# Sixteen rows of the first weight tile moved to ScalarE's DMA queue, ahead of its quarters of x

## The chip, the cores and the metric

The kernel runs on all 8 cores of one Trainium2 chip; each core takes one sequence of the batch. The metric is the time on the device in microseconds of the slowest core. All arithmetic is in float32. The engines of a core are called here TensorE (PE), VectorE (DVE), ScalarE (ACT), GpSimd (POOL) and SyncE (SP); SP and ScalarE each have a DMA queue of their own in this kernel.

## The reference

One decoder layer: a state-space block (Mamba style) over 112 rows of width 1024, then a cross attention without projections, then a router with a bias mix. Only the beginning bears on the change:

```python
x = x + _L0_attn_ref(_layernorm(x, axis=-1), W_in, conv_w, ...)   # this block
x = x + _L0_xattn_ref(_layernorm(x, axis=-1), ctx_4096)
x = x + _L0_ffn_ref(_layernorm(x, axis=-1), router_weight, ...)

def _L0_attn_ref(hidden_states, W_in, conv_w, conv_b, W_x, W_dt, b_dt, A_log, D, W_out):
    proj = hidden_states @ W_in.T                 # (112, 1024) @ (1024, 4096)
    x, gate = (proj[..., :D_IN], proj[..., D_IN:])
    ...                                           # causal convolution over 4 rows, silu
    ssm = x @ W_x.T
    ...                                           # rms norms, step sizes, the scan
    return y @ W_out.T
```

## The kernel before

**The start.** x comes in four quarters of 256 columns (112 rows of 1 KB each) into `rows`: SP issues quarters 0 and 2 (L319), ScalarE's queue quarters 1 and 3 (L439). VectorE takes them in the order 0, 1, 2, 3 (L814, each after its own quarter), aggregates mean and variance (L818); ScalarE makes the reciprocal deviation from them (L428, L430); VectorE normalises four quarters (L829); TensorE turns them in eight pieces (L595), ScalarE copies the turned pieces to `xnT` (L435), and then TensorE can multiply. While nothing is there to multiply, TensorE runs twelve products on the identity (L717). Behind its two issues ScalarE loads its activation table (L440).

**The weights.** The input projection is cut in 32 tiles of 128 output channels. A tile is 128 partitions by 1024 values, 512 KB, and lies as 128 rows of 4 KB in memory. The first 16 are the x tiles, the next 16 the gate tiles. The tiles go through a ring of 11 buffers, `wr`; SP issues them in order behind its quarters of x, waiting for a free buffer from the twelfth on. Tile 0 alone comes in two halves of 512 columns (L309 and L310): the first raises the semaphore `first_weights`, the second the ordinary one of buffer 0. Tile 1 is one transfer (L312), then come the constants (L323, 176 KB), then tile 2 and the others (L312).

**TensorE.** For each x tile eight products of 128 by 128 weights with 112 columns (L619) are summed; each shows as two matmul instructions in the profile, 16 for a tile. Before the first product of tile 0 TensorE waits for `first_weights` (L612), before the fifth for the second half (L614); for every other tile it waits for the whole (L606). The results go to four PSUM buffers in turn. From the fifth tile on TensorE also waits until the convolution of the tile four before is done.

**Behind the x tiles.** ScalarE starts each tile's convolution (L453), VectorE adds the other three taps (L843), ScalarE applies silu (L449). The small projection `ssm` collects over all tiles (L633); VectorE copies its result when it is complete (L856). From there on come the step sizes, the broadcast of the state rows, the scan in 64 units on VectorE beside ScalarE (decays) and GpSimd, the output projection on TensorE, the attention and the router.

Of the kernel before, what the change touches and what calls it, by code (L numbers as in the profile page):

```python
# [51 lines left out]
USE = {what: n for n, what in enumerate(USES)}  # L52

CONTEXT_AT = 2 * NI
KV_ROWS = ((0, 112), (112, SC))

SSM_PARTS = ((0, 8), (8, 16))
# [49 lines left out]
def decoder_layer(nc, x, ctx, ctx_t, w_in, w_out, w_x, w_dt, consts, means, w_router, b_router, e_bias, out):  # L107
    bc_rows = nc.dram_tensor("bc_rows", (2 * NS, L), F32, kind="Internal").ap()
    kmean_row = nc.dram_tensor("kmean_row", (SK,), F32, kind="Internal").ap()
    with ExitStack() as stack:  # L110
        def sb(name, shape):
            return stack.enter_context(nc.sbuf_tensor(name, shape, F32))
# [4 lines left out]
        def sem(name):  # L117
            return stack.enter_context(nc.semaphore(name))
# [7 lines left out]
        wr = sb("wr", [P, SLOTS, NK * P])  # L126
# [75 lines left out]
        first_weights = sem("first_weights")  # L202
        w_in_sem = [sem(f"w_in{s}") for s in range(SLOTS)]
# [89 lines left out]
        def half(t, k):  # L293
            return t[:, k * HALF:(k + 1) * HALF]

        def quarter(t, k):
            return t[:, k * QUARTER:(k + 1) * QUARTER]
# [3 lines left out]
        @block.sync  # L301
        def _(sp):
            def load_tile(n):
                kind, t = USES[n]
                src = {"x": w_in[t], "gate": w_in[(NI + t) % (2 * NI)], "out": w_out[t % NI]}[kind]
                if n >= SLOTS:
                    sp.wait_ge(w_used, n - SLOTS + 1)
                if n == 0:
                    sp.dma_start(half(wr[:, 0, :], 0), half(src, 0)).then_inc(first_weights, 16)  # L309
                    sp.dma_start(half(wr[:, 0, :], 1), half(src, 1)).then_inc(w_in_sem[0], 16)  # L310
                else:
                    sp.dma_start(wr[:, n % SLOTS, :], src).then_inc(w_in_sem[n % SLOTS], 16)  # L312

            def load_states(s, first, end):
                part = bc_rows[s * NS + first:s * NS + end, :].rearrange("n t -> (n t)")
                return sp.dma_start(bc_all[:, s, first:end, :].rearrange("p n t -> p (n t)"), part.partition_broadcast(P))

            for p in (0, 2):
                sp.dma_start(quarter(rows, p), quarter(x, p)).then_inc(x_in[p], 16)  # L319
            for n in range(len(USES)):  # L320
                load_tile(n)
                if n == 1:
                    sp.dma_start(cst[:, :], consts).then_inc(const_in, 16)  # L323
                if n in SSM_LOAD:
                    part = SSM_LOAD.index(n)
                    tiles = slice(*SSM_PARTS[part])
                    sp.dma_start(wx[:, tiles, :], w_x[:, tiles, :]).then_inc(wx_in[part], 16)
                if n == NI:
                    sp.dma_start(mean_w[:, :], means).then_inc(mean_in, 16)
                    sp.dma_start(wdt[0:R, :], w_dt[0:R, :]).then_inc(wdt_in, 16)  # L330
                    sp.wait_ge(zeros_ready, 1)
                    sp.dma_start(wdt[R:R + 1, :], w_dt[R:R + 1, :]).then_inc(wdt_in, 16)
                if n == BC_AT:
                    sp.wait_ge(bc_ready, 1)
                    sp.dma_start(bc_rows, bc[R:SSM, :]).then_inc(bc_stored, 16)
                    sp.wait_ge(bc_stored, 16)
                    load_states(1, CHUNK, NU).then_inc(c1_in, 16)
                    load_states(0, NU, NS).then_inc(b2_in, 16)
                    load_states(1, NU, NS).then_inc(c2_in, 16)
                if n == CONTEXT_AT:  # L340
                    for first, end in KV_ROWS:
                        sp.dma_start(kv[first:end, :, :], ctx.rearrange("(c p) n -> p c n", p=SC)[first:end]).then_inc(kv_in, 16)
                    sp.dma_start(kT[:, :, :], ctx_t).then_inc(kT_in, 16)
                    sp.dma_start(rw[:, :, :], w_router).then_inc(rw_in, 16)
                    sp.dma_start(rb[:, :], b_router[0, :].partition_broadcast(P)).then_inc(rw_in, 16)
                    sp.dma_start(eb[:, :], e_bias).then_inc(eb_in, 16)
            sp.wait_ge(kmean_ready, 3)
            sp.dma_start(kmean_row.rearrange("(p c) -> p c", p=SC), kmean[:, :]).then_inc(kmean_stored, 16)
            sp.wait_ge(kmean_stored, 16)
            sp.dma_start(kmean_all[:, :], kmean_row.partition_broadcast(P)).then_inc(kmean_in, 16)  # L350
            sp.wait_ge(res_ready, 2)
            sp.dma_start(half(out, 0), half(res, 0)).then_inc(stored, 16)
            sp.wait_ge(res_ready, 4)
            sp.dma_start(quarter(out, 3), quarter(res, 3)).then_inc(stored, 16)
            sp.wait_ge(stored, 48)
# [68 lines left out]
        def _(act):  # L424
# [7 lines left out]
            def norm_columns(k):  # L432
                for p, (a, b) in enumerate(PIECES[k]):
                    act.wait_ge(xT_full, BEFORE[k] + p + 1)
                    act.copy(xnT[:, a:b, :], XNT[k][p][:, 0:(b - a) * L]  # L435
                             .rearrange("p (k t) -> p k t", k=b - a)).then_inc(xT_ready, 1)

            for p in (1, 3):
                act.dma_start(quarter(rows, p), quarter(x, p)).then_inc(x_in[p], 16)  # L439
            act.preload_act_table_set(LOG_EXP)  # L440
# [86 lines left out]
            def context_mean(c):  # L527
                if c == 0:
                    act.wait_ge(kv_in, 16 * len(KV_ROWS))
                    act.wait_ge(dt_ready, len(DT_PARTS))  # L530
# [61 lines left out]
        def _(pe):  # L592
# [11 lines left out]
            def weights(what):  # L604
                n = USE[what]
                pe.wait_ge(w_in_sem[n % SLOTS], 16 * (n // SLOTS + 1))  # L606
                return wr[:, n % SLOTS, :]

            def project(what, o, ks=range(NK)):
                if what == ("x", 0):  # L610
                    if ks[0] == 0:
                        pe.wait_ge(first_weights, 16)  # L612
                    if ks[0] == NK // 2:
                        pe.wait_ge(w_in_sem[0], 16)  # L614
                    w = wr[:, 0, :]
                else:
                    w = weights(what) if ks[0] == 0 else wr[:, USE[what] % SLOTS, :]
                for k in ks:
                    last = pe.matmul(o, lhsT=w[:, k * P:(k + 1) * P], rhs=xnT[:, k, :], start=(k == 0), stop=(k == NK - 1))  # L619
                if ks[-1] == NK - 1:  # L620
                    last.then_inc(w_used, 1)

            def x_tile(i, ks=range(NK)):
                if i >= 4 and ks[0] == 0:
                    pe.wait_ge(conv_step, (KC - 1) * (i - 3))
                project(("x", i), XB[i % 4][:, 0:L], ks)

            def ssm_tile(i):
                for part, (first, _) in enumerate(SSM_PARTS):
                    if i == first:  # L630
                        pe.wait_ge(wx_in[part], 16)
                pe.wait_ge(x_silu, i + 1)
                last = pe.matmul(YB[0:SSM, 0:L], lhsT=wx[:, i, :], rhs=xs[:, i, :], start=(i == 0), stop=(i == NI - 1))  # L633
                if i == NI - 1:
                    last.then_inc(ssm_full, 1)

            def gate_tile(t, ks=range(NK)):
                g, j = t // GT, t % GT
                if j == 0 and ks[0] == 0:
                    if g:  # L640
                        pe.wait_ge(dt_ready, g + 1)
                project(("gate", t), GATE_BANK[g][:, j * L:(j + 1) * L], ks)
# [429 lines left out]
```

## Time and profile before

| | |
|---|---|
| median of 3 runs | 177.47 us (177.38 to 178.16) |
| the profiled execution's own time | 177.93 us |
| its span, the slowest core (core 2) | 176.1 us |
| spans of the eight cores | 173.9 to 176.1 us |
| TensorE, VectorE busy on core 2 | 159.6 us (91%), 131.1 us (74%) |
| ScalarE, GpSimd busy on core 2 | 111.1 us (63%), 100.1 us (57%) |
| DMA of core 2 | 32.80 MB, mean 186 GB/s |

The span runs from a core's first to its last instruction; the time on the device is a little longer, here by 1.8 us. A landing is the time from the start of a DMA's issue to the moment at which its semaphore has its full count. The granted clock is given as a share of TensorE's full speed. Start times on different cores are each counted from that core's own first instruction.

### The profile page before, as it was taken

To read this page: it belongs to the slowest core of one execution; us is meant where nothing else is said; L and a number is where in the kernel's file an instruction comes from. 1 tells how busy PE (TensorE), PEld (TensorE's weight loads), DVE (VectorE), ACT (ScalarE), POOL (GpSimd) and SP (SyncE) were. 2 spreads that over 40 slices of the span, in tenths; PEclk is the share of its full clock that TensorE was granted. 3 is DMA by queue.
4 is the path that set the end of the run, shared out by engine and by line. 5 is a ranking of instruction groups with operands and counts; after the bars stand their busy time and mean duration, and the time that the engine had idled before them with its cause. 6 is when DMAs were issued, how large, how long until landed. Compare 5 with 4: busy or idle time off the path is not lost. (4 is left out here: it accounts for less than half of the span.)

```text
span 176.1 us, 3144 instructions; the slowest of 8 cores (173.9 to 176.1 us)
## 1 busy us (share of the span) xinstructions
PE 159.6 (91%) x1096; PEld 132.1 (75%) x1096; DVE 131.1 (74%) x189; ACT 111.1 (63%) x384; POOL 100.1 (57%) x65
## 2 busy tenths in 40 slices
PE   6979999998999989988699896999989899999982
PEld 6969999997999889978689864655727455457871
DVE  5634646543395899999999999999999976615763
ACT  2344233225488999999998999999977730122240
POOL 1000202202066988999799999899999769900000
PEclk9999999999957999999999999999999999999998
DMA  4899999999229999999969997465010000000003
GB/s 122 236 309 332 334 328 305 323 229 362 91 77 179 301 341 308 267 298 287 295 202 333 354 347 251 121 209 154 2 44 0 0 0 0 4 0 0 0 4 104
DMA packets 10263, 32.80 MB, mean 186 GB/s; under 512 B 1536, under 2 KB 2592, under 8 KB 10055
## 3 DMA queue, kind: packets, MB, share of 16 engines
q1 hardware_dynamic: 9864, 32.26, 59.6%
q10 hardware_dynamic: 384, 0.34, 0.6%
q8 instruction: 9, 0.15, 0.4%
q14 instruction: 6, 0.05, 0.2%
HBM read 32.13 MB, written 0.47 MB: 185 GB/s over the span
## 5 line engine op out<-in xcount | busy, mean ns | idle before, releaser
L411 POOL TENSOR_TENSOR h<-h,bc_all 128x896 f32<-128x896 f32 x31 | 64.4, 2095 | 8.0 <-DVE h L902 6.0
L902 DVE TENSOR_TENSOR_SCAN h<-decay,drv 128x896 f32<-128x896 f32 x30 | 60.0, 2011 | 1.9 <-ACT decay L514 1.4
L514 ACT ACTIVATE decay<-decay,a_neg 128x111 f32<-128x111 f32 x220 | 56.9, 352 | 1.1 <-DVE h L902 1.1
L619 PE MATMUL shared<-xnT,wr 128*128 128x112 f32 x256 | 34.0, 288 | 0.0
L619 PEld LDWEIGHTS shared<-xnT,wr 128*128 128x128 f32 x256 | 32.5, 205 | 0.2 <-issue 0.2
L595 PE MATMUL y<-ident,h 128*112 128x128 f32 x240 | 29.8, 273 | 1.0 <-POOL h L411 1.0
L619 PE MATMUL decay<-xnT,wr 128*128 128x112 f32 x256 | 29.4, 276 | 1.2 <-DMA wr<-w_in 1.2
L699 PE MATMUL shared<-wr,v 128*112 128x512 f32 x64 | 30.2, 594 | 0.0
L595 PEld LDWEIGHTS y<-ident,h 128*112 128x112 f32 x240 | 26.6, 134 | 4.8 <-POOL h L411 3.3
L619 PEld LDWEIGHTS decay<-xnT,wr 128*128 128x128 f32 x256 | 29.0, 192 | 1.3 <-DMA wr<-w_in 1.3
L843 DVE SCALAR_TENSOR_TENSOR xs<-decay,cst,xs 128x111 f32<-128x111 f32 (+2 forms) x48 | 15.8, 331 | 14.3 <-ACT xs L453 13.2
L370 POOL TENSOR_TENSOR xd<-xs,cst 128x448 f32<-128x448 f32 x4 | 3.7, 933 | 38.3 <-ACT xs L449 38.3
L891 DVE TENSOR_TENSOR drv<-u,bc_all 128x896 f32<-128x896 f32 x22 | 23.4, 1068 | 0.0
L398 POOL TENSOR_TENSOR drv<-u_pool,bc_all 128x896 f32<-128x896 f32 x9 | 18.9, 2104 | 0.9 <-DVE bc_all L931 0.9
L453 ACT ACTIVATE xs<-decay,cst 128x112 f32<-128x112 f32 x16 | 7.1, 443 | 18.5 <-PE decay L619 18.5
L699 PEld LDWEIGHTS shared<-wr,v 128*112 128x112 f32 x64 | 10.1, 177 | 8.3 <-issue 7.9
L514 ACT ACTIVATE decay<-dt,a_neg 128x111 f32<-128x111 f32 x36 | 11.7, 369 | 0.0
L421 POOL TENSOR_TENSOR kT<-kT,kmean_all 128x375 f32<-128x375 f32 x8 | 8.4, 1088 | 0.0
L717 PE MATMUL y<-ident 128*128 128x128 f32 x34 | 6.8, 384 | 1.6 <-POOL ident L363 1.6
L384 POOL TENSOR_TENSOR u_pool<-dt,xs 128x448 f32<-128x448 f32 (+1 forms) x5 | 4.9, 976 | 5.8 <-DVE dt L867 5.8
L510 ACT COPY decay<-dt 128x112 f32<-128x112 f32 x18 | 5.0, 276 | 4.2 <-DVE h L902 3.0
L717 PEld LDWEIGHTS y<-ident 128*128 128x128 f32 x34 | 6.4, 290 | 1.6 <-POOL ident L363 1.6
(140 smaller groups left out, 156.6 us busy)
## 6 DMA issues: line engine op xcount, KB each, us to landing
wr<-w_in SPq DMA_DIRECT2D x31, 512.0 KB, 14.8
wr<-w_out SPq DMA_DIRECT2D x16, 512.0 KB, 13.4
kT<-ctx_t SPq DMA_DIRECT2D x1, 1500.0 KB, 23.2
kv<-ctx SPq DMA_DIRECT2D x1, 1344.0 KB
bc_all<-bc_rows SPq DMA_DIRECT2D x2, 448.0 KB, 7.5
wx<-w_x SPq DMA_DIRECT2D x2, 384.0 KB, 17.4
wr<-w_in SPq DMA_DIRECT2D x2, 256.0 KB, 6.3
wdt<-w_dt SPq DMA_DIRECT2D x1, 512.0 KB
```

Of the source, the lines that this page charges most:

```text
L398: pool.tensor_tensor(drv[:, q % DRIVES, :, :], by_tile(q, u_pool[:, tile // GT % 2, :, :]), by_state(q, 0), ALU.mult).then_inc(pool_drive, 1)
L411: pool.tensor_tensor(hc, hc, by_state(q, 1), ALU.mult).then_inc(hc_done, 1)
L421: pool.tensor_tensor(keys, keys, kmean_all[:, :].rearrange("q (p c) -> q c p", p=SC), ALU.add).then_inc(kT_centred, 1)
L453: act.activation(xs[:, i, :], XB[i % 4][:, 0:L], ACT.Identity, bias=cb[:, i:i + 1], scale=cw[:, i, KC - 1:KC]).then_inc(conv_started, 1)
L514: ins = act.activation(decay[q % DECAYS][:, r, 1:L], src, ACT.Exp, scale=a_neg[:, tile, n0 + r:n0 + r + 1])
L595: return pe.matmul(o, lhsT=i, rhs=ident[0:k, 0:k], start=start, stop=stop, is_transpose=True)
L619: last = pe.matmul(o, lhsT=w[:, k * P:(k + 1) * P], rhs=xnT[:, k, :], start=(k == 0), stop=(k == NK - 1))
L699: last = pe.matmul(OUT[k][0:L, :], lhsT=v[:, t, :], rhs=w[:, k * HALF:(k + 1) * HALF], start=(t == 0), stop=(t == NI - 1))
L717: pe.matmul(o[:, 0:P], lhsT=ident[:, :], rhs=ident[:, :], start=True, stop=True)
L843: dve.scalar_tensor_tensor(xs[:, i, back:L], XB[i % 4][:, 0:L - back], cw[:, i, KC - 1 - back:KC - back], xs[:, i, back:L], ALU.mult, ALU. ...
L891: dve.tensor_tensor(drv[:, q % DRIVES, :, :], by_tile(q, u), by_state(q, 0), ALU.mult).then_inc(drive_done, 1)
L902: dve.tensor_tensor_scan(o, D[q % DECAYS][:, 0:RUNS * L], drv[:, q % DRIVES, :, :].rearrange("p r t -> p (r t)"), 0.0, ALU.mult, ALU.add). ...
```

## The change

Rows 0 to 15 of tile 0 are no longer loaded by SP's two halves but by one transfer of ScalarE's queue, of full width (16 rows of 4 KB, 64 KB), which is issued ahead of ScalarE's quarters of x. SP's two halves keep rows 16 to 127. The new transfer raises `first_weights` as well, and TensorE waits for a count of 32 instead of 16 ahead of its first product with tile 0. Nothing else changes.

```diff
+HEAD_ROWS = 16
...
                 if n == 0:
-                    sp.dma_start(half(wr[:, 0, :], 0), half(src, 0)).then_inc(first_weights, 16)
-                    sp.dma_start(half(wr[:, 0, :], 1), half(src, 1)).then_inc(w_in_sem[0], 16)
+                    sp.dma_start(half(wr[HEAD_ROWS:, 0, :], 0), half(src[HEAD_ROWS:], 0)).then_inc(first_weights, 16)
+                    sp.dma_start(half(wr[HEAD_ROWS:, 0, :], 1), half(src[HEAD_ROWS:], 1)).then_inc(w_in_sem[0], 16)
...
+            act.dma_start(wr[0:HEAD_ROWS, 0, :], w_in[0, 0:HEAD_ROWS, :]).then_inc(first_weights, 16)
             for p in (1, 3):
                 act.dma_start(quarter(rows, p), quarter(x, p)).then_inc(x_in[p], 16)
...
                     if ks[0] == 0:
-                        pe.wait_ge(first_weights, 16)
+                        pe.wait_ge(first_weights, 32)
```

## Rows read from the trace of the kernel before

**Rows 1.** Spans of cores 1, 2, 4 and 7, with their mean granted clock.

```profile
core 1: 175.8 us, clock 0.976
core 2: 176.1 us, clock 0.977
...
core 4: 175.4 us, clock 0.986
...
core 7: 174.3 us, clock 0.982
```

**Rows 2.** First piece of the chain that ended last, core 2: start, length.

```profile
134.89 1.45 DVE h L902
```

**Rows 3.** Core 2 in order of time: start, length, instruction, count, idle before.

```profile
0.75 0.90 ACTq L439 DMA_DIRECT2D rows<-x  x2
...
1.65 0.42 SPq L309 DMA_DIRECT2D wr<-w_in  x1
1.68 1.28 ACT L440 ACT_TABLE_LOAD   x1 [1.68 <-PEq L1065]
...
3.54 7.05 SPq L312 DMA_DIRECT2D wr<-w_in  x10
3.63 0.43 DVE L814 BATCH_NORM_STATS2 stats<-rows 112x6 f32<-112x256 f32 x1 [0.39 <-DMA rows<-x]
4.40 1.11 DVE L814 BATCH_NORM_STATS2 stats<-rows 112x6 f32<-112x256 f32 x3 [0.35 <-DMA rows<-x]
...
8.16 3.79 PE L619 MATMUL decay<-xnT,wr 128*128 128x112 f32 x32
...
13.11 13.09 PE L619 MATMUL decay<-xnT,wr 128*128 128x112 f32 x115 [1.16 <-DMA wr<-w_in]
```

**Rows 4.** Landings, core 2: ScalarE's quarters (1, 3); half 0; tile 2.

```profile
DMA to landing us min/median/max: 3.6/3.7/3.9
...
DMA to landing us min/median/max: 6.1/6.1/6.1
...
DMA to landing us min/median/max: 9.5/9.5/9.5
```

**Rows 5.** TensorE in order of time: two rows core 1, two core 4, one core 7.

```profile
8.44 3.74 PE L619 MATMUL decay<-xnT,wr 128*128 128x112 f32 x32
12.75 7.51 PE L619 MATMUL decay<-xnT,wr 128*128 128x112 f32 x65 [0.58 <-DMA wr<-w_in]
...
8.53 3.74 PE L619 MATMUL decay<-xnT,wr 128*128 128x112 f32 x32
12.99 7.17 PE L619 MATMUL decay<-xnT,wr 128*128 128x112 f32 x62 [0.72 <-DMA wr<-w_in]
...
8.65 11.56 PE L619 MATMUL decay<-xnT,wr 128*128 128x112 f32 x99
```

**Rows 6.** In order of time: VectorE's copy on cores 2, 1, 7; TensorE, core 2.

```profile
43.11 0.27 DVE L856 COPY ssm<-y 96x112 f32<-96x112 f32 x1 [0.71 <-PE y L633]
...
42.76 0.27 DVE L856 COPY ssm<-y 96x112 f32<-96x112 f32 x1 [0.71 <-PE y L633]
...
42.48 0.27 DVE L856 COPY ssm<-y 96x112 f32<-96x112 f32 x1 [0.71 <-PE y L633]
...
43.87 0.40 PE L736 MATMUL shared<-ssm_sq,mean_w 96*96 96x112 f32 x2 [0.57 <-DVE ssm_sq L858]
```

**Rows 7.** Busy time from 48 to 56 us, cores 2 and 7; clock third last.

```profile
48.00:56.00 8.00, 8.00 (x44) 7.80 (x43) 5.86 (x10) 6.87 (x27) 4.87 (x3) 0.57 0.51 111
...
48.00:56.00 8.00, 8.00 (x57) 7.89 (x57) 6.48 (x10) 7.80 (x29) 5.37 (x4) 0.79 0.59 135
```

**Rows 8.** Three stretches of core 2; the last two columns are DMA share, GB/s.

```profile
2.00:3.50 1.50, 1.50 (x9) 1.50 (x9) 1.24 (x2) 0.96 (x1) 0.00 (x0) 1.00 0.88 261
3.50:5.00 1.50, 1.50 (x9) 1.50 (x9) 1.02 (x3) 0.00 (x0) 0.00 (x0) 1.00 0.52 102
5.00:6.50 1.50, 1.50 (x9) 1.50 (x9) 0.80 (x4) 0.50 (x2) 0.00 (x0) 1.00 0.84 183
```

## The prediction

> **What bounds the kernel now.** I read the spans of the cores first. The slowest are cores 2 and 1, 1.7 us behind core 7, with core 4 between them [rows 1]. The time that is reported is that of the slowest core, so a change counts only where it moves cores 1, 2 and 4. The chain that ended last begins at 134.89 us [rows 2] and so says nothing of the start, where the change lies. I therefore went forwards through the first 14 us of core 2 in order of time.
>
> There, SP and ScalarE each issue two quarters of x, SP issues half 0 of tile 0 at 1.65 us, and VectorE takes the statistics: quarter 0 at 3.63 us, then a wait of 0.35 us for a transfer of x (quarter 1), then quarters 1 to 3 in one go, 4.40 to 5.51 us. The first product with tile 0 starts at 8.16 us. The 32 instructions of tiles 0 and 1 end at 11.95 us, and only at 13.11 us does TensorE go on, released by a transfer [rows 3]. That is a wait of 1.16 us for tile 2.
>
> The landings say which transfers are late [rows 4]. Quarter 1 takes 3.6 us from its issue and quarter 3 takes 3.9, so both are on VectorE's path (issued at 0.75 and about 1.19, landed at about 4.4 and 5.1; VectorE reaches quarter 3 at about 5.14). Half 0 lands at 1.65 + 6.1 = 7.75 us, before the 8.16 at which TensorE first wants it. The 32 instructions of tiles 0 and 1 run without a wait, so half 1 and tile 1 are in time too. Tile 2, issued at 3.54, takes 9.5 us and lands at 13.0: that is what core 2 waits for. **So the tile whose loading is changed is not waited for; x ahead of it is on the path up to 8.16 us, and tile 2 behind it is from 11.95 us on.**
>
> The other cores hold the same pattern in other proportions [rows 5]. Core 1 starts tile 0 at 8.44, is done with two tiles at 12.18 and goes on at 12.75 (0.57 us of cover). Core 4 goes on at 12.99 after 0.72 us of waiting. Core 7 starts at 8.65 and waits for no weights. VectorE's copy after the last x tile comes at 43.11 on core 2, 42.76 on core 1 and 42.48 on core 7 [rows 6], 30.0 us behind the restart on cores 1 and 2. From there to the end core 2 needs 133.0 us and core 1 133.1, but core 7 only 131.9. The difference of 1.1 us is the clock: TensorE had run at the upper of the two levels (2.4 GHz), with an idle piece of 0.57 us before 43.87 [rows 6], and between 48 and 56 us its granted clock averages 0.57 on core 2 and 0.79 on core 7, a mix of that level and the lower one (1.2 GHz) with more of the lower on core 2; core 2 got through 44 matmul instructions there, core 7 through 57 [rows 7]. So a core's span is its restart, plus 30.0, plus 131.9 to 133.0 by how long the clock fell.
>
> **The change part by part.** (1) SP's two halves carry 112 rows instead of 128. The number of SP's issues is the same, and the rows hardly enter into an issue's time (0.45 us each for ScalarE's 112 rows, 0.42 for SP's 128 [rows 3]), so SP gains nothing and tiles 1 and 2 are issued when they are now: 0.
>
> (2) ScalarE issues one more transfer ahead of quarters 1 and 3. Its two issues take 0.90 us [rows 3], so one is 0.45 us: both quarters are asked for 0.45 us later. The table load behind them moves from 1.68 to about 2.1 us and ends at 3.4; the first activation comes after the statistics, behind 5.51, so that is covered. Behind the quarters stand the four statistics, and behind these everything up to 8.16 us. Since VectorE already sat idle for quarter 1, at least 0.45 us passes through in full on core 2.
>
> (3) The 16 rows are 64 KB that move before quarters 1 and 3, and the quarters, later by 0.45, meet more of half 0's rows. The trace before has no such order, so I bound it. Low: the issue alone, 0.45. High: quarter 3 lands no later than half 0 does now, 7.75 us instead of 5.14, so 2.6. Between: 65.5 kB at the 183 GB/s of the stretch from 5.0 to 6.5 us takes 0.36 us, at the 102 GB/s of 3.5 to 5.0 us 0.64 [rows 8]; with the issue that makes 0.8 to 1.1. I take **1.0**, nearer the low end, because quarter 3 already now travels beside half 0 (issued 0.46 us later, landing 2.6 us after it) and pays only 0.3 us more than quarter 1. Tile 0's own arrival stays in cover: half 0 has 0.41 us to spare on core 2 and 1.4 after the shift. Without that cover each 0.1 us of delay of half 0 would cost 0.1.
>
> The Trainium skill (DMA: Bandwidth & Descriptors, Rules for kernel authors) speaks against this edit: it says that two transfers to disjoint sets of partitions share the same sixteen DMA engines, and that issuing from several engines saves only sequencer time. The trace agrees so far as SP's issue time is not what tile 0 waits for. By that rule the total would be the same as mine without any gain in arrival.
>
> (4) Tile 2's landing. The bytes ahead of it are the same; 16 rows go as one piece of 4 KB instead of two of 2 KB. Bounds: no change at the one end; at the other it comes before it is wanted, as on core 7, which doesn't wait. I take 0, since DMA is 0.84 busy in the last of the three stretches and no byte is saved. A loss of the same kind (16 more completion signals) I hold below 0.1 us.
>
> **The sum**, against the profiled execution (span 176.1, 177.93 with what lies around it; the median of the runs is 177.47). Core 2: 8.16 + 1.0 + 3.79 = 12.95, still before 13.11, so +0. Core 1: 8.44 + 1.0 + 3.74 = 13.18 against 12.75, so +0.43 and a span of 176.2. Core 4: 8.53 + 1.0 + 3.74 = 13.27 against 12.99, so +0.28 and 175.7. Core 7: +1.0 and 175.3. The slowest goes from 176.1 to 176.2: +0.1, that is 178.0 in the profile's terms and **177.6** against the median. The wait moves: TensorE waits longer for x and less for tile 2.
>
> **Rivals.**
> A. Nothing shows: only the 0.45 us of the issue. Core 1 would be ready at 12.63 (wanted 12.75), core 4 at 12.72 (12.99), core 2 at 12.40 (13.11): no slow core moves, 177.5. For it: quarter 3's 3.9 us held although half 0 was in flight. Against: 64 KB ahead of it aren't free.
> B. Slower: the late quarters take turns with the halves of tile 0, row for row. Quarter 3's 112 rows of 1 KB would then have 112 rows of 2 KB between them, 229 kB; with the 64 KB that is 295 kB, 1.1 us at the 261 GB/s of 2.0 to 3.5 us and 2.9 at 102 [rows 8], on top of the issue, less the part that is paid now. At a shift of 2.1 us core 1 restarts at 14.28, +1.53, span 177.3: 178.7. It decides against my forecast from a shift of 1.8 us on, where core 1 is 1.2 us later. For it: the low rate of 3.5 to 5.0 us. Against: the 0.3 us above.
> The Trainium skill has this as a rule (the same page, Queues, rings and completion order): every DMA engine goes round the queues that have work, one packet at a time. No row here shows the single turns.
> C. Faster: tile 2 lands early and the shift is only 0.45. Core 1 then restarts at 12.63 and core 2 at 12.40, the slowest span is 175.7, -0.4. That alone stays inside the measurement's grain. Only if the long fall of the clock on cores 1 and 2 also shrinks to core 7's, another 1.1 us each, does core 4 (12.72, so 175.1) become the slowest, 1.0 less than now: 176.5.
> D. The clock alone: core 4 gets the long fall of core 2 instead of a shorter one. With its +0.28 it ends at 12.99 + 0.28 + 30.0 + 133.1 = 176.4, +0.3 or a little more: 177.8.
>
> **How the numbers follow.** The forecast has 0.45, A 0.20, B 0.22, C 0.06, D 0.07. The measurement of this kernel tells about 0.5% (0.9 us) from no change; by that the forecast, A and D are "same", 0.72, B is slower, C faster. Range: below it reaches to 177.0, half of the way to C, since C needs two things at once; above to 178.8, B at a shift of 2.1, and leaves out B's upper end (a shift of 2.6 gives core 1 +2.0 and 179.2).
>
> **What would show it.** Quarter 3's last statistic ends near 6.5 us on core 2 instead of 5.51, and tile 0 starts near 9.2. The wait for tile 2 falls from 1.16 to under 0.3 us on core 2 and is gone on cores 1 and 4; tile 2 lands at 13.0 as before. The copy behind the x tiles stands at 43.1 on core 2 and 43.2 on core 1. Core 7's span grows by the shift. I am wrong if quarter 3 lands after about 7 us (B), if tile 2 lands more than 0.5 us earlier or later, or if a core starts to wait for tile 0 itself.

## The result and the profile after

The changed kernel takes 181.56 us (median of 4 runs, 181.22 to 181.81) against 177.43 us (median of 4, 177.38 to 178.16) for the kernel before on the same chip: a ratio of 1.0215, with a 95% interval of 1.0185 to 1.0246. It is 4.1 us slower. The forecast was 177.6 us with a range up to 178.8, so it missed, and by size it went beyond even rival B. The profiled execution took 181.22 us. (In several experiments below either kernel was at times some per cent longer for reasons outside the kernels, so a time is given only from executions free of that, and for the rest the landings, start times and granted clock of the first 50 us are read.)

Spans and clock of the cores; the kernel before had its slowest core at 176.1 us, and core 3, now the slowest, at 174.1 us [rows 1 has cores 1, 2, 4 and 7]:

```profile
core 1: 178.3 us, clock 0.971
core 2: 177.6 us, clock 0.981
core 3: 179.4 us, clock 0.967
core 4: 179.0 us, clock 0.968
...
core 7: 179.1 us, clock 0.964
```

Core 2 of the changed kernel in order of time (start, length, engine, line, count, idle time before and what ended it), which answers to [rows 3]:

```profile
0.74 0.42 ACTq L439 DMA_DIRECT2D wr<-w_in  x1
...
1.19 0.92 ACTq L441 DMA_DIRECT2D rows<-x  x2
...
1.65 0.42 SPq L310 DMA_DIRECT2D wr<-w_in  x1
...
2.14 1.28 ACT L442 ACT_TABLE_LOAD   x1 [2.14 <-issue]
...
3.74 1.18 DVE L816 BATCH_NORM_STATS2 stats<-rows 112x6 f32<-112x256 f32 x3 [0.50 <-DMA rows<-x]
7.50 0.43 DVE L816 BATCH_NORM_STATS2 stats<-rows 112x6 f32<-112x256 f32 x1 [2.59 <-DMA rows<-x]
...
9.36 0.73 PE L597 MATMUL shared<-ident,xn 112*128 112x112 f32 x4 [2.32 <-DVE xn L831]
```

Its landings, which answer to [rows 4]: the 16 rows (issued at 0.74 us), quarters 1 and 3 (min, median and max of the two, issued at 1.19 and 1.65), half 0 (issued at 1.65), tile 2 (issued at 3.52):

```profile
DMA to landing us min/median/max: 2.8/2.8/2.8
DMA to landing us min/median/max: 2.9/4.4/5.8
DMA to landing us min/median/max: 5.6/5.6/5.6
DMA to landing us min/median/max: 8.8/8.8/8.8
```

Three statistics run as soon as their quarters are there. Then VectorE waits 2.59 us for quarter 3, which before landed at about 5.1 us and now at 1.65 + 5.8 = 7.45, just behind half 0 (1.65 + 5.6 = 7.25). On all eight cores quarter 3 took 3.5 to 4.4 us from an issue at 1.19 before, and takes 5.8 to 6.4 from an issue at 1.64 now, 0.2 to 0.3 us behind half 0. Quarter 1 did not suffer: 1.19 + 2.9 = 4.1.

Busy time on core 2 in the three stretches of [rows 8] (the last three columns: granted clock, DMA share, GB/s):

```profile
2.00:3.50 1.50, 1.50 (x9) 1.50 (x9) 1.24 (x2) 1.28 (x1) 0.00 (x0) 1.00 1.24 281
3.50:5.00 1.50, 1.50 (x9) 1.50 (x9) 1.18 (x3) 0.00 (x0) 0.00 (x0) 1.00 0.54 55
5.00:6.50 1.50, 1.50 (x9) 1.50 (x9) 0.00 (x0) 0.00 (x0) 0.00 (x0) 1.00 0.97 260
```

From 3.5 to 5.0 us less moves than before on every core: 50 to 180 GB/s now, 102 to 262 before. Quarter 3 used to land at the end of that stretch and now has to outlast it.

The slowest core is core 3. TensorE's first turn, its products with the weights and VectorE's copy behind the x tiles, in order of time, first in the kernel before:

```profile
6.99 0.73 PE L595 MATMUL shared<-ident,xn 112*128 112x112 f32 x4 [0.79 <-DVE xn L829]
...
8.21 23.50 PE L619 MATMUL decay<-xnT,wr 128*128 128x112 f32 x208
...
41.81 0.27 DVE L856 COPY ssm<-y 96x112 f32<-96x112 f32 x1 [0.71 <-PE y L633]
```

and in the changed kernel, which answers to [rows 5] and [rows 6]:

```profile
9.76 0.74 PE L597 MATMUL shared<-ident,xn 112*128 112x112 f32 x4 [2.69 <-DVE xn L831]
...
11.17 24.72 PE L621 MATMUL decay<-xnT,wr 128*128 128x112 f32 x208
...
45.98 0.27 DVE L858 COPY ssm<-y 96x112 f32<-96x112 f32 x1 [0.71 <-PE y L635]
```

There is no wait for weights left in 24.72 us of products; all eight cores look so. But TensorE sat idle for 2.69 us between its last product on the identity and the first turn, and then ran on a lower clock. Core 3 from 8 to 16 us before, and then in the changed kernel in stretches of 2 us and for the 8 us from 48 on as in [rows 7] (the third last column is the granted clock):

```profile
8.00:16.00 8.00, 8.00 (x73) 8.00 (x73) 3.43 (x11) 4.60 (x12) 0.00 (x0) 1.00 0.99 309
```

```profile
10.00:12.00 2.00, 2.00 (x12) 1.69 (x11) 0.68 (x3) 1.60 (x5) 0.00 (x0) 0.63 1.07 365
12.00:14.00 2.00, 2.00 (x12) 2.00 (x11) 0.45 (x2) 0.07 (x1) 0.00 (x0) 0.52 0.96 283
14.00:16.00 2.00, 2.00 (x20) 2.00 (x20) 0.90 (x3) 0.45 (x1) 0.00 (x0) 1.00 0.95 315
...
48.00:56.00 8.00, 7.96 (x50) 7.50 (x49) 5.84 (x11) 5.33 (x18) 2.90 (x2) 0.72 0.30 70
```

A clock of 0.52 is nearly all of 12 to 14 us at the lower level (1.2 GHz), with 12 matmul instructions where the upper one gives 20. Before, every core had 1.00 from 8 to 16 us. Now cores 1 to 5, idle 2.3 to 2.8 us, average 0.79, and cores 0, 6 and 7, idle 3.3 to 3.6 us, average 0.57 to 0.59.

So the loss splits, for five cores (profiled executions, us; the products' time is from tile 0's start to the copy, without waits for weights):

| core | tile 0 starts | wait for tile 2 | products | copy | copy to end | span |
|---|---|---|---|---|---|---|
| 1 | 8.44 to 11.02, +2.58 | -0.58 | 33.74 to 35.01, +1.27 | +3.27 | -0.8 | +2.5 |
| 2 | 8.16 to 10.75, +2.59 | -1.16 | 33.79 to 34.89, +1.10 | +2.53 | -1.0 | +1.5 |
| 3 | 8.21 to 11.17, +2.96 | 0 | 33.60 to 34.81, +1.21 | +4.17 | +1.1 | +5.3 |
| 4 | 8.53 to 11.26, +2.73 | -0.72 | 33.96 to 34.80, +0.84 | +2.85 | +0.7 | +3.6 |
| 7 | 8.65 to 11.40, +2.75 | 0 | 33.83 to 35.74, +1.91 | +4.66 | +0.1 | +4.8 |

Cores 0, 5 and 6 look the same: tile 0 starts 3.18, 2.92 and 3.41 us later, and the copy comes 4.79, 3.70 and 4.67 us later. Averaged over the eight cores, tile 0 starts 2.9 us later, 0.4 us of waiting for tile 2 is given back and the products take 1.3 us more, which puts the copy 3.8 us and the end of the span 4.0 us later. Of the five in the table, cores 3 and 7 had been ahead and had no wait to give back, and they pay the most.

### The profile page after: what moved, and what is told of

The parts are those of the page before. It is cut to its first block and busy times, and to the rows that moved or that the text cites. A ratio compares the mean times of both kernels' runs of the same rounds, so it can differ in the third digit from the quotient of the medians.

```text
span 179.4 us, 3145 instructions; the slowest of 8 cores (177.6 to 179.4 us)
## 1 busy us (share of the span) xinstructions
PE 160.9 (90%) x1096; PEld 133.4 (74%) x1096; DVE 131.4 (73%) x189; ACT 111.5 (62%) x384; POOL 100.0 (56%) x65
## 5 line engine op out<-in xcount | busy, mean ns | idle before, releaser
L621 PE MATMUL decay<-xnT,wr 128*128 128x112 f32 x256 | 30.4, 282 | 0.0
L621 PEld LDWEIGHTS decay<-xnT,wr 128*128 128x128 f32 x256 | 30.2, 200 | 0.0
L516 ACT ACTIVATE decay<-dt,a_neg 128x111 f32<-128x111 f32 x36 | 11.7, 371 | 0.0
```

What stands on the lines that cost most here:

```text
L516: ins = act.activation(decay[q % DECAYS][:, r, 1:L], src, ACT.Exp, scale=a_neg[:, tile, n0 + r:n0 + r + 1])
```

## The experiments

Diffs of the first experiment and of the last are against the kernel before, the others against the changed kernel. "Takes" is from the issue to the landing.

**Theories.** T, by turns: a queue that is served alone keeps its head start; once ScalarE's and SP's queues both have work, quarter 3 and half 0 go in turns and land together. What counts is only which was asked for first; the 64 KB count for nothing. V, volume: the 64 KB ahead of quarter 3 delay it. Later, when the low rate of 3.5 to 5.0 us stood out, TS: it comes from where tile 0's rows lie, since all eight cores read the same ones. Beside these stands the clock: TensorE's idle time ahead of its first turn brings it down, whatever made it idle.

**The issue without the volume.** The kernel before, with a transfer of 1 KB where the changed kernel has its 64 KB. Tile 0 stays whole on SP's queue.

```diff
+            act.dma_start(pad[:, 0:16], w_in[0, 0:16, 0:16]).then_inc(pad_in, 16)
             for p in (1, 3):
```

> The kernel before, with one small transfer (16 rows of 64 bytes, 1 KB in all, into a spare tile) issued by ScalarE's queue ahead of its quarters of x. So quarters 1 and 3 are asked for 0.45 us later, and hardly a byte moves ahead of them. Theory T (turns): what hurts is that quarter 3 is now issued no earlier than half 0 of tile 0, so that SP's rows of weights take turns with it; then quarter 3 lands at 7 us or later (7.5 on core 2 in the changed kernel, 5.1 before) and the time is 180.5 to 181.6. Theory V (volume): what hurts is the 64 KB ahead of the quarters in ScalarE's queue; then quarter 3 lands only 0.5 us later than before, near 5.6, and the time is 177.4 to 178.

Core 2 in order of time, and under it its landings, for quarters 1 and 3 and for half 0:

```profile
0.75 0.42 ACTq L441 DMA_DIRECT2D pad<-w_in  x1
1.21 0.92 ACTq L443 DMA_DIRECT2D rows<-x  x2
1.65 0.42 SPq L311 DMA_DIRECT2D wr<-w_in  x1
...
8.61 0.43 DVE L818 BATCH_NORM_STATS2 stats<-rows 112x6 f32<-112x256 f32 x1 [3.80 <-DMA rows<-x]
...
12.02 3.17 PE L623 MATMUL decay<-xnT,wr 128*128 128x112 f32 x20
```

```profile
DMA to landing us min/median/max: 2.8/4.9/6.9
...
DMA to landing us min/median/max: 6.7/6.7/6.7
```

Quarter 3 takes 5.6 to 7.2 us on the eight cores, within 0.2 us of half 0, and tile 0 starts at 10.5 to 12.3 us. Practically the whole lateness is there with 1 KB ahead instead of 64. V falls as the main cause; the term that matters is the issue, 0.45 us. What may be left for the 64 KB is small: quarter 3 takes 6.3 us here and 6.0 us in the second run below as a mean over the cores, against 6.2 in the changed kernel and 6.5 to 6.8 in the four runs of the section on the clock, which have the same transfers in the same order.

A second run of the same kernel:

> The kernel before with one small transfer (1 KB) ahead of ScalarE's quarters of x, again, for its time; its first run had quarter 3 at 7.3 to 8.9 us with hardly a byte ahead of it. If the lost head start is the whole cause, the time is the changed kernel's, 181 to 182, ratio 1.018 to 1.027. If the 64 KB ahead have a part in the time, it is below 1.015.

Quarter 3 took 5.4 to 6.6 us, tile 0 started at 10.4 to 11.7, and the profiled execution took 181.07 us (another 181.63; the kernel before on that chip 177.26): as long as the changed kernel's 181.22, without its 64 KB.

**The other order on ScalarE's queue.** The changed kernel with the 16 rows behind quarters 1 and 3.

```diff
-            act.dma_start(wr[0:HEAD_ROWS, 0, :], w_in[0, 0:HEAD_ROWS, :]).then_inc(first_weights, 16)
             for p in (1, 3):
                 act.dma_start(quarter(rows, p), quarter(x, p)).then_inc(x_in[p], 16)
+            act.dma_start(wr[0:HEAD_ROWS, 0, :], w_in[0, 0:HEAD_ROWS, :]).then_inc(first_weights, 16)
```

> The changed kernel, with ScalarE's transfer of the 16 rows issued behind its quarters of x instead of ahead of them. T and V agree here: the quarters are issued as before, nothing is ahead of them, quarter 3 lands near 5.1 us on core 2 and the time is that of the kernel before within 0.5% (176.8 to 178.2). A theory by which the 112-row halves, the third transfer or the count of 32 cost the time would leave it at 181.

Quarter 3 is back at 3.2 to 4.6 us from an issue at 1.2, tile 0 starts at 8.3 to 9.0, the copy is at 42.6 to 44.1. The 16 rows, issued at 1.67, take 5.0 to 7.2 us, longest on core 0, whose first product with tile 0 had to wait for them (they landed at 8.9 us, half 0 at 6.3):

```profile
9.00 3.89 PE L621 MATMUL decay<-xnT,wr 128*128 128x112 f32 x32 [1.30 <-DMA wr<-w_in]
```

> The changed kernel with the 16 rows behind ScalarE's quarters of x, again, for its time; in its first run quarter 3 landed as in the kernel before, but the 16 rows landed up to 8.9 us and were waited for on one core (1.3 us), and tile 2 was waited for on seven. Ratio to the kernel before 0.998 to 1.008.

The second run: quarter 3 at 3.3 to 5.2 us, tile 0 at 8.5 to 9.8, the copy at 42.6 to 44.6, waits for the 16 rows of 1.03 us on core 2 and 0.61 on core 6. Neither run has a time that can be compared, so the expectation on it stays open. By the copy, 43.3 and 43.4 us as a mean over the cores against 46.3 in the changed kernel and 42.5 before, most of the loss is gone, though not all: so it is not the halves of 112 rows, the third transfer or the count of 32 that cost it. And splitting the tile over two queues wins nothing even in this order: the small transfer lands 0.6 to 3.1 us after half 0, which was asked for at the same moment.

**SP's head start taken away as well.** If only the order of asking counts, SP's half 0 can be asked for later too. One 1 KB transfer on SP's queue ahead of half 0, in the changed kernel.

```diff
                 sp.dma_start(quarter(rows, p), quarter(x, p)).then_inc(x_in[p], 16)
+            sp.dma_start(pad[:, 0:16], w_in[0, 0:16, 0:16]).then_inc(pad_in, 16)
```

> The changed kernel, with one small transfer (1 KB, into a spare tile) on SP's queue between its quarters of x and half 0 of tile 0, so that half 0 is issued 0.45 us later, again behind ScalarE's quarter 3. The 64 KB still go ahead of the quarters. T: quarter 3 gets its head start back and lands 0.5 to 1.2 us later than before (5.6 to 6.3 on core 2), the time is 177.5 to 178.8. V: nothing is won, quarter 3 lands at 7.5 to 8 and the time stays at 181 or a little above.

Core 2, in order of time:

```profile
2.10 0.42 SPq L312 DMA_DIRECT2D wr<-w_in  x1
...
3.93 1.57 DVE L820 BATCH_NORM_STATS2 stats<-rows 112x6 f32<-112x256 f32 x4 [0.69 <-DMA rows<-x]
...
8.14 3.74 PE L625 MATMUL decay<-xnT,wr 128*128 128x112 f32 x32
```

Quarter 3 takes 3.2 to 3.9 us on cores 1, 2, 5 and 6, and 5.0 to 6.0 on the other four; tile 0 starts at 8.14 to 8.89 on the first four and at 10.02 to 11.02 on the others. The head start is back at 0.46 us and the 64 KB are still ahead on all cores, yet half of the cores are as early as in the kernel before: what T says, but not everywhere, and its time of 177.5 to 178.8 was missed, for the profiled execution took 180.85 us. What makes the other four late, although the order is that of the kernel before, can be the 64 KB or that both requests come 0.45 us later; no run separates the two. So I gave quarter 3 one issue's length more, with two such transfers:

> The changed kernel, with two small transfers (1 KB each, into a spare tile) on SP's queue between its quarters of x and half 0 of tile 0: half 0 is issued 0.9 us later than in it, so 0.45 us behind the lead that quarter 3 had in the kernel before. With one such transfer quarter 3 came back to 4.8 to 5.5 us on four of eight cores and to 6.6 to 7.7 on the others. If the order of the two queues is the whole cause, now all eight cores have quarter 3 at 4.8 to 5.7 us and start tile 0 at 8.1 to 9.0. Tiles 1 and 2 are issued 0.9 us later as well, so that tile 2 may land 0 to 0.9 us later. If the 64 KB ahead were a cause of their own, it stays above 6.

```profile
2.58 0.42 SPq L312 DMA_DIRECT2D wr<-w_in  x1
...
4.35 1.54 DVE L821 BATCH_NORM_STATS2 stats<-rows 112x6 f32<-112x256 f32 x4 [1.10 <-DMA rows<-x]
```

That is core 2 again: the four statistics in one go. Now all eight cores have quarter 3 early, at 3.2 to 4.3 us. The copy comes at 42.4 to 43.4 us except on core 0 (45.03), and the profiled execution takes 178.52 us, 2.7 us less than the changed kernel, though two useless transfers were added. A second run:

> The changed kernel with two small transfers on SP's queue ahead of half 0, again, for its time; its first run had quarter 3 back at 4.9 to 5.9 us on all cores. If the lost head start is the whole cause, the time comes back to that of the kernel before or up to 1 us above it, since the weights are issued 0.9 us later: ratio 0.998 to 1.007.

Quarter 3 at 3.3 to 4.3 us, tile 0 at 8.2 to 9.5, three of four runs at 179.17 to 179.71 us. It doesn't fall to 177.3, the kernel before on that chip, nor to the 1.007 times that which I had allowed. A part of that is that all of tile 0 is asked for 0.9 us later: core 7 waits 1.02 us for weights. But core 3, the slowest at 177.4 us, waits for none; its copy comes at 43.19 and it needs 134.2 us from there, 1.9 us more than in the kernel before.

**What quarter 3 lands behind.** The 112 rows of SP in one transfer of 4 KB rows instead of two of 2 KB; TensorE waits for all of tile 0 up front.

```diff
-                    sp.dma_start(half(wr[HEAD_ROWS:, 0, :], 0), half(src[HEAD_ROWS:], 0)).then_inc(first_weights, 16)
-                    sp.dma_start(half(wr[HEAD_ROWS:, 0, :], 1), half(src[HEAD_ROWS:], 1)).then_inc(w_in_sem[0], 16)
+                    sp.dma_start(wr[HEAD_ROWS:, 0, :], src[HEAD_ROWS:]).then_inc(w_in_sem[0], 16)
```

> The changed kernel, with SP's 112 rows of tile 0 as one transfer of 4 KB rows instead of two halves of 2 KB rows; TensorE waits for all of tile 0 ahead of its first product. Quarter 3 is 112 rows, and so is what SP has queued beside it. If the queues take turns row for row (T), quarter 3 now has to sit out 112 rows of 4 KB and lands with the whole of tile 0: about 1 us later than in the changed kernel, near 8.5 to 9, as close behind tile 0's landing as it was behind half 0's (within 0.3 us). If they share by bytes, quarter 3 lands as it did with halves, 7.5 to 8. Time 181.5 to 184.

Core 2's landings, quarters 1 and 3 and then the 112 rows:

```profile
DMA to landing us min/median/max: 4.4/5.9/7.5
...
DMA to landing us min/median/max: 7.3/7.3/7.3
```

Quarter 3 takes 7.0 to 8.0 us (mean 7.45), 1.2 us more than in the changed kernel, and again 0.1 to 0.3 us behind whatever SP had asked for at the same moment. It lands with its neighbour, however big that is. One execution gave a time, 183.04 us, 1.5 us above the changed kernel's median. In the other direction, four transfers of 1 KB rows:

```diff
-                    sp.dma_start(half(wr[HEAD_ROWS:, 0, :], 0), half(src[HEAD_ROWS:], 0)).then_inc(first_weights, 16)
-                    sp.dma_start(half(wr[HEAD_ROWS:, 0, :], 1), half(src[HEAD_ROWS:], 1)).then_inc(w_in_sem[0], 16)
+                    for p, s in enumerate((first_weights, first_weights, third, w_in_sem[0])):
+                        sp.dma_start(quarter(wr[HEAD_ROWS:, 0, :], p), quarter(src[HEAD_ROWS:], p)).then_inc(s, 16)
```

> The changed kernel, with SP's 112 rows of tile 0 as four transfers of 1 KB rows. If the queues take turns row for row (T), quarter 3 sits out 112 rows of 1 KB only and lands with the first quarter of tile 0: about 1 us earlier than in the changed kernel, near 6 to 7 on most cores. If they share by bytes it lands at 7.5 to 8 as before. TensorE waits for two of the four quarters of the tile, of which SP issues the later ones 0.45 to 1.3 us later, so that tile 2 can come 0.5 us later. Time 179 to 181.5.

Quarter 3 took 7.2, 6.3, 6.2, 6.8, 3.5, 5.0, 5.9 and 6.5 us, a mean of 5.9: 0.3 us less than in the changed kernel, with two cores (4 and 5) back or nearly so. I had expected a full us. The runs of the section on the clock, with the same transfers as the changed kernel, have means of 6.5 to 6.8 us, so a single run can be off by some 0.5 us; beside them both sizes move quarter 3, by +0.7 to 1.0 us and by -0.5 to 0.8.

**More rows on ScalarE's queue.** `HEAD_ROWS` 32 instead of 16.

> The changed kernel with 32 rows instead of 16 ahead of ScalarE's quarters of x (128 KB; SP keeps 96 rows). By volume (V) quarter 3 is later by what 64 KB more take, 0.2 to 0.6 us. By turns (T) it has 6 rows a DMA engine of half 0 beside it instead of 7 and lands no later, 0 to 0.3 us earlier, just behind half 0 again.

Quarter 3 took 6.3 to 7.3 us (mean 6.7, half 0 5.7 to 7.0), 0.5 us later than in the changed kernel's profile. That is what V had expected (0.2 to 0.6 us) and not what T had (0 to 0.3 us earlier). But the four runs of the section on the clock, with 16 rows, have means of 6.5 to 6.8 us as well, so one run does not tell. A small part of volume can't be excluded, up to about 0.5 us for 64 KB more.

**Why so little moves from 3.5 to 5.0 us.** First TS: tile 0's rows from the core's own context, which no other core reads (here and in the next kernel the products of tile 0 are made with wrong weights). The second half is changed in the same way as the first.

```diff
-                    sp.dma_start(half(wr[HEAD_ROWS:, 0, :], 0), half(src[HEAD_ROWS:], 0)).then_inc(first_weights, 16)
+                    sp.dma_start(half(wr[HEAD_ROWS:, 0, :], 0), half(ctx[HEAD_ROWS:P], 0)).then_inc(first_weights, 16)
...
-            act.dma_start(wr[0:HEAD_ROWS, 0, :], w_in[0, 0:HEAD_ROWS, :]).then_inc(first_weights, 16)
+            act.dma_start(wr[0:HEAD_ROWS, 0, :], ctx[0:HEAD_ROWS, :]).then_inc(first_weights, 16)
```

> The changed kernel, with all 128 rows of tile 0 read from the core's own context (rows 0 to 127 of ctx, as wide as the tile's rows) instead of the weights, which all eight cores read from one place at the same time; so the first x tile is computed from wrong weights, and everything behind it, while all transfers keep their sizes and their order. Theory TS (turns with slow rows): quarter 3 is late because its rows take turns with tile 0's rows, and these are slow because eight cores ask for the same memory at once. Then DMA moves over 200 GB/s from 3.5 to 5.0 us instead of 50 to 180, quarter 3 lands at 5.3 to 6.3 us, and the clock doesn't fall before the first product; time 177.5 to 179 where the chip lets it be seen. Theory TO (turns alone): the rows are as slow wherever they come from, quarter 3 lands at 7.5 to 8 again.

The rate of 3.5 to 5.0 us was 236, 54, 59, 100, 43, 195, 75 and 248 GB/s on cores 0 to 7, and quarter 3 took 4.3 to 7.5 us, still at most 0.4 us behind half 0. Cores 0, 5 and 7 had a good rate, five had not, and it was on cores 0 and 5 that quarter 3 was earliest (4.3 and 5.0 us). Then the same from x, which is being read at that time anyway:

> The changed kernel, with tile 0's rows read from the core's own x (its 112 rows for SP's halves, 16 of them for ScalarE's transfer) instead of the weights; the first x tile and what follows is computed from wrong weights, sizes and order of all transfers are kept. Reading from the core's own context left the rows slow on five of eight cores, so a place shared by eight cores isn't what makes them slow. If it is the first touch of a stretch of memory, rows of x, which were just read, are fast: DMA moves over 200 GB/s from 3.5 to 5.0 us on all cores and quarter 3 lands at 5.3 to 6.3 us. If the rows are slow wherever they come from, quarter 3 lands at 7 to 9 us, just behind half 0, as in the changed kernel.

30 to 70 GB/s on all cores, quarter 3 at 6.1 to 7.1 us, and 182.22 us against 178.39 on the same chip (ratio 1.0227, 1.0151 to 1.0303). Rows that nobody has read before are not it either. TS falls as the whole cause in both forms. What stays untested is the rest of SP's queue: tile 1, asked for at 2.58 us, was still read by all eight cores from one place.

Last, nothing of SP's at all until x is there:

```diff
                 if n == 0:
+                    for p in (0, 1, 2, 3):
+                        sp.wait_ge(x_in[p], 16)
```

> The changed kernel, with SP waiting until all four quarters of x have landed before it issues tile 0. By turns, quarter 3 has nothing beside it and lands at 4.4 to 5.2 us on all cores, although the 64 KB are ahead of it. Half 0 is issued near 5 us and the first product waits for it. If the slow stretch belongs to the first rows of tile 0 it moves with them, to 6.5 to 8 us, and half 0 needs 5 to 6 us again (landing at 10 to 11, the time 180 or more); if it belongs to the time 3.5 to 5 us, half 0 lands 3.5 to 4.5 us after its issue (8.5 to 9.5, the time 178 to 180).

Core 1, half 0's landing (issued at 4.7 us) and TensorE's products:

```profile
DMA to landing us min/median/max: 2.7/2.7/2.7
```

```profile
8.13 1.95 PE L623 MATMUL decay<-xnT,wr 128*128 128x112 f32 x16
12.17 3.23 PE L623 MATMUL decay<-xnT,wr 128*128 128x112 f32 x14 [2.09 <-DMA wr<-w_in]
```

Quarter 3 takes 3.2 to 3.9 us on seven cores (4.4 on core 5), although the same 64 KB are ahead of it: this is the cleanest evidence against volume alone. And half 0, asked for at 4.7 to 5.9 us, lands after 2.6 to 3.4 us, at 7.3 to 9.0 us; asked for at 1.65 it landed at 7.3 to 7.9. Asking three microseconds earlier had brought it little, which fits a poor stretch that goes with the time, about 3.5 to 5 us, and not with tile 0's rows. It isn't shown, since half 0 has nothing beside it here, and hardly anything was asked for in the stretch itself. Tile 0 starts at 8.1 to 8.8 us on seven cores (9.55 on core 5), but then waits 0.4 to 2.1 us for the other half or for a later tile. The gain is spent: 181.69 us (181.59 to 182.74) against 178.39, ratio 1.0214 (1.0146 to 1.0281).

**The clock.** TensorE's idle time filled: more products on the identity, 22 and then 26 instead of 12, in the changed kernel.

```diff
-WARM_UP = 12
+WARM_UP = 26
```

> The changed kernel, with 22 instead of 12 products on the identity ahead of the first turned rows, so that TensorE is busy while x is late. It leaves quarter 3's landing as it is. If the clock that fell to 0.5 between 10 and 16 us costs 1.2 to 2.5 us of the 4.1 us lost, the granted clock stays at 1.0 there, tiles 0 and 1 take 3.8 instead of about 6 us, and the time falls to 179 to 180.3. If the clock only shifts the wait (to the transfers of tile 2 and later ones, which would then be waited for), the time stays above 180.8.

> The changed kernel with 26 products on the identity ahead of the first turned rows (12 in it, 22 in the run before, where five of eight cores kept the full clock and their copy behind the x tiles came 1.2 us or more earlier). Quarter 3 stays late. The clock is to stay at 1.0 between 8 and 16 us on all cores; tiles 0 and 1 take 3.8 us. If the clock's part of the loss is 1.2 us or more, the time is 178.8 to 180.2; if it is not, above 180.8.

> The changed kernel with 26 products on the identity again, for its time and its clock on another occasion. In the run before, seven of eight cores kept the full clock and took 33.4 to 33.5 us from the first product with tile 0 to VectorE's copy, against 34.7 to 35.7 in the changed kernel. Expected: the same 33.4 to 33.6 us on nearly all cores with quarter 3 still at 7 to 9 us, and a time 1 to 2 us below the changed kernel's 181.56, if the chip lets it be seen.

> The changed kernel with 26 products on the identity, again, for its time; in two runs 15 of 16 cores kept the full clock and had their copy 1.3 to 2.3 us earlier for the same start of tile 0. Quarter 3 stays late by 2.7 us. If the loss is the late start plus the clock that fell after it, the time is 1.2 to 2.2 us below the changed kernel's, ratio to the kernel before 1.008 to 1.016.

The second run with 26, core 3: its clock from 8 to 16 us, its products, its copy.

```profile
8.00:16.00 8.00, 6.66 (x58) 6.11 (x57) 3.52 (x12) 3.04 (x10) 0.00 (x0) 1.00 0.99 320
...
11.74 23.39 PE L621 MATMUL decay<-xnT,wr 128*128 128x112 f32 x208
...
45.22 0.27 DVE L858 COPY ssm<-y 96x112 f32<-96x112 f32 x1 [0.71 <-PE y L635]
```

208 instructions in 23.39 us instead of 24.72, and 33.48 us from first product to copy instead of 34.81, although tile 0 starts later (quarter 3 is as late as ever, 5.5 to 7.4 us over these four runs). With 22, six of eight cores kept 1.00; cores 2 and 4, idle 1.63 and 1.96 us, fell to 0.79. With 26, seven of eight in the first run (core 0, idle 1.78 us, fell to 0.79 and was the slowest at 180.1 us), and all eight in the two others, with idle times of at most 1.34 us. Every core that kept its clock needs 33.5 us from the first product to the copy; those that fell to 0.79, here and in the changed kernel, need 34.7 to 35.1, and the changed kernel's cores 0, 6 and 7 need 35.4 to 35.7. So the fall costs 1.2 to 1.6 us where it was short and 1.9 to 2.3 where it was long, and filling the idle time takes it away. It is a second cost, and the smaller one. It is shown at the copy, which comes at 44.7 to 45.2 us as a mean over the cores in the four runs against 46.3 in the changed kernel; it is not shown in the time. The times with 26 were 181.94 in the first run and 180.38 and 182.29 us in the third, against 181.22 to 181.81. So the expected times of these two runs were missed (178.8 to 180.2 us, and 1.008 to 1.016 times the kernel before, where 180.38 is 1.018), and the other two gave none that can be compared. The late quarter remains.

**A try for a faster kernel.** In the kernel before, cores 1, 2, 4 and 6 wait for tile 2, and the constants (176 KB) go ahead of it. Here they go behind it:

```diff
-                if n == 1:
+                if n == 2:
                     sp.dma_start(cst[:, :], consts).then_inc(const_in, 16)
```

> The kernel before, with the 176 KB of constants issued behind tile 2 instead of ahead of it. Not a test of the two theories but of what bounds the start of the kernel before on its slowest cores: tile 2 lands some 0.4 to 0.6 us earlier, which takes that much from the waits of 0.6 to 1.2 us on cores 1, 2 and 4; the first convolution waits for the constants to about 13 us, which VectorE makes up before TensorE needs it. Time 176.6 to 177.4, 0.1 to 0.8 us below the kernel before. If the wait only moves to tile 3 or to the convolution: no difference.

The ratio was 0.9999 (0.9900 to 1.0098): no difference shows, though one below 1% can't be excluded. On cores 1 and 4 the wait moves one tile on (0.59 and 0.72 us ahead of tile 3), core 7 now waits 1.11 us ahead of tile 0. Core 4:

```profile
8.22 5.59 PE L619 MATMUL decay<-xnT,wr 128*128 128x112 f32 x48
14.54 5.72 PE L619 MATMUL decay<-xnT,wr 128*128 128x112 f32 x49 [0.72 <-DMA wr<-w_in]
```

No kernel here was shown to be faster than the one before.

## Why the prediction was wrong

**What bounds the kernel before: right.** Up to 8.2 us it is x, and behind it tile 2 on the slow cores. Tile 0 itself was never waited for, before or after.

**(1) SP's issues: right.** Half 0 is issued at 1.65, tile 2 at 3.52 us; before 1.65 and 3.54.

**(2) ScalarE's issue: right in size, wrong in what it is worth.** The quarters are asked for at 1.19 and 1.65 instead of 0.75 and 1.19, 0.45 us later, and the table load is covered. But I carried the 0.45 us to the end of the chain as 0.45 us. The two runs with 1 KB show that this issue, with hardly a byte, puts tile 0's start at 10.4 to 12.3 us instead of 8.1 to 8.7.

**(3) The shift of 1.0 us: this is the step that failed.** Quarter 3's landing moved by 2.3 us on core 2 (5.1 to 7.45), and tile 0's start by 2.6 on cores 1 and 2 and by 3.4 on core 6, at or above the upper bound of 2.6 that I had given, "quarter 3 lands no later than half 0 does now". That bound was the answer: quarter 3 lands with half 0. I chose the low end with an argument that does not hold, "quarter 3 already now travels beside half 0 and pays only 0.3 us". In the kernel before it was issued at 1.19 and half 0 at 1.65: it had one issue's head start, and so it wasn't beside half 0 but ahead of it. The change removed exactly that. The mechanism was that of rival B, turns with half 0, which I held at 0.22 and priced by adding bytes at a rate; what sets it off, the order of the two issues, I had in the rows and did not use. Its price of a shift of 2.1 was low as well, for the low rate of 3.5 to 5.0 us fell further (102 to 55 GB/s on core 2) while I had taken it to stay.

The Trainium skill (DMA: Bandwidth & Descriptors, Queues, rings and completion order) says that an engine goes round the queues that have work, a packet at a time. The landings agree with that: 5.8 us for quarter 3 beside 5.6 for half 0 on core 2, and 7.5 beside 7.3 when SP's rows are 4 KB. Whether the turns go by single rows or by whole shares of a transfer no run here tells apart.

**(4) Tile 2's landing: missed, without consequence.** 12.3 us on core 2 instead of 13.0; I had taken 0 and named 0.5 us earlier as the limit, so it passed that by 0.2. It didn't matter, as TensorE comes there at 10.75 + 3.74 = 14.5 us at the earliest. The waits for tile 2 went, as forecast.

**The sum: a term was missing, and the wrong core was in view.** Behind a shift of 1.0 us TensorE would have idled 0.9 to 1.3 us ahead of its first turn on cores 1, 2 and 4 (an estimate from its rows before: the last product on the identity ends at about 7.0 to 7.1 us, the first turn starts at 6.9 to 7.3); behind one of 2.6 to 3.4 it idled 2.3 to 3.6 and its clock fell, +0.8 to 1.9 us in the products. I looked for the clock only behind the copy (rival D). And a shift of 3 us uses up every wait that could be given back, so cores 3 and 7, which had none, became as slow as any.

**Rivals.** A (nothing but 0.45) and C (a gain) are excluded by the time. The later clock fall of rival D did lengthen on cores 3 and 4 (copy to end +1.1 and +0.7), while cores 1 and 2 won 0.8 and 1.0 there. B decided.

## What to carry to other kernels

Where a small transfer that everything waits for shares the DMA engines with big ones of another queue, compare the issue times of the two before the bytes: one issue of 0.45 us put ahead of it cost 2.6 to 3.4 us here, since it took a head start away. If its cushion is one issue long, put nothing ahead of it, of any size. And when such a shift leaves TensorE idle, look at the granted clock behind the idle piece before adding up.

## What the runs showed of the hardware that I had not expected

- 1 KB or 64 KB ahead of the quarters made little difference: quarter 3 took 6.0 and 6.3 us as a mean over the cores with 1 KB, 6.2 to 6.8 in five runs with 64 KB.
- From about 3.5 to 5.0 us after the start the DMA engines moved as little as 24 GB/s on a core (core 3 of the first run with 1 KB) and 50 to 102 on six of eight cores of the changed kernel, with work in both queues. Reading tile 0's rows from a private place or from x did not end it (43 to 100 GB/s on five of eight cores, 30 to 70 on all). Its cause stays open.
- Behind 2.3 to 3.6 us of idle TensorE, right after its first products on the identity, the clock fell from the upper to the lower level, for some 3.5 us on core 3 and over 6 on core 7 of the changed kernel; such a fall lost 1.2 to 2.3 us. Over all runs here it fell each time that this idle time was 1.78 us or more. The length alone doesn't decide below that: it fell behind 1.41 us (core 0 with tile 0's rows from the context) and held behind 1.76 us (core 5 with two transfers of 1 KB on SP's queue).
- One issue's head start for quarter 3 over half 0 was enough on four cores of eight with the 64 KB ahead of it, and two were enough on all. In the kernel before one was enough on all; with the 16 rows behind the quarters it was enough on 15 cores of 16 (5.2 us on core 0 in the second run).
